# A graph network with expert and attention layers: the first input tile gets a transfer of its own

## What was changed

The first transfer of x held tiles 0 and 1 and stood behind the three bias loads. Now tile 0 is a transfer of its own right behind the edge lists. SyncE waits until it has landed before it issues tile 1 and Wr. Tiles 2 and 3 are issued behind the nine bias copies instead of ahead of Wr. ScalarE waits for tiles 0 and 1 one by one.

```diff
             sp.dma_start(dst_i, a["dst"].rearrange("(g e) -> g e", e=EG)).then_inc(edges_in, 16)
+            x_tiles = a["x"].rearrange("(t p) n -> p t n", p=ROWS)
+            sp.dma_start(regA[0:ROWS, 0:1, :], x_tiles[:, 0:1, :]).then_inc(x_first, 16)
             for i, n in enumerate(("bl0", "bl1", "b2")):
                 sp.dma_start(bias_c[:, i, :], a[n].rearrange("(p j) -> p j", j=FC)).then_inc(bias_in, 16)
-            x_tiles = a["x"].rearrange("(t p) n -> p t n", p=ROWS)
-            sp.dma_start(regA[0:ROWS, 0:2, :], x_tiles[:, 0:2, :]).then_inc(x_first, 16)
             sp.dma_start(wA[:, :, :], w_view(a["Wl0T"])).then_inc(sage0_in, 16)
-            sp.dma_start(regA[0:ROWS, 2:4, :], x_tiles[:, 2:4, :]).then_inc(x_second, 16)
+            sp.wait_ge(x_first, 16)
+            sp.dma_start(regA[0:ROWS, 1:2, :], x_tiles[:, 1:2, :]).then_inc(x_first, 16)
             sp.dma_start(wB[:, :, :], w_view(a["Wr0T"])).then_inc(sage0_own_in, 16)
             sp.wait_ge(bias_cut_set, 4)
             sp.wait_ge(bias_zero, 1)
             for r in range(3):
                 for i in range(3):
                     sp.dma_start(biases[32 * r:32 * r + 1, i, :], bias_cut[:, r, i, :]).then_inc(bias_set, 16)
+            sp.dma_start(regA[0:ROWS, 2:4, :], x_tiles[:, 2:4, :]).then_inc(x_second, 16)
             sp.dma_start(regA[0:ROWS, 4:TILES, :], x_tiles[:, 4:TILES, :]).then_inc(x_in, 16)
...
                 o, rows_ = norm_x[0:ROWS, :], regA[0:ROWS, t, :]
-                if t == 0:
-                    act.wait_ge(x_first, 16)
+                if t < 2:
+                    act.wait_ge(x_first, 16 * (t + 1))
                 elif t == 2:
                     act.wait_ge(x_second, 16)
```

## The computation

```python
edge_index = jnp.stack([src, dst])
x = x + sage_sage(layernorm(x), edge_index)      # two SAGE layers
x = x + product_key_experts(layernorm(x))
x = x + gin(layernorm(x), edge_index)
x = x + grouped_query_attention(layernorm(x))    # one of three options, by a router

def sage_conv(x, src, dst, Wl, bl, Wr):
    msg = x[src]
    summed = segment_sum(msg, dst, num_segments=1250)
    cnt = segment_sum(ones, dst, num_segments=1250)
    mean = summed / maximum(cnt, 1.0)[:, None]
    return mean @ Wl.T + bl + x @ Wr.T
```

## Baseline

| what | value |
|---|---|
| time, median of 3 runs | 1034.22 us (1033.82 to 1034.62) |
| the profiled execution's own time | 1034.22 us |
| its span | 1032.2 us |
| TensorE busy | 971.6 us (94%) |
| VectorE busy | 666.7 us (65%) |
| ScalarE busy | 452.0 us (44%) |
| VectorE busy from 60 to 108 us | 48.00 of 48.00 us |
| TensorE busy from 60 to 108 us | 48.00 of 48.00 us |
| DMA in the first 25.8 us | 141 GB/s |

### Profiler output for the unedited kernel

How to read it: one execution, slowest core, us unless ns; L and a number is a source line. 1 busy time by engine, 2 the same in 40 slices (tenths; PEclk the granted TensorE clock), 3 DMA queues, 4 the chain that set the end, 5 groups by cost and what they waited for, 6 DMA issues and landing times.

```text
span 1032.2 us, 21553 instructions
## 1 busy us (share of the span) xinstructions
PE 971.6 (94%) x7340; PEld 702.6 (68%) x7340; DVE 666.7 (65%) x1954; ACT 452.0 (44%) x1034; POOL 212.2 (21%) x357
## 2 busy tenths in 40 slices
PE   4999998979999999897999889999999999999997
PEld 2555566657777777586878645547888888888885
DVE  6999662499999999990132354406676666766663
ACT  5545311144555555554211333315555555555552
POOL 3111000155666666774000000000000000000000
PEclk9999999999999999998999989999999999999999
DMA  5600100000000000210000053100000000000000
GB/s 141 170 2 1 51 12 1 12 12 12 11 10 10 10 10 11 94 67 2 2 1 2 1 156 67 41 10 1 2 10 11 10 10 0 10 10 10 10 0 20
DMA packets 23404, 26.29 MB, mean 25 GB/s; under 512 B 7751, under 2 KB 14151, under 8 KB 23345
## 3 DMA queue, kind: packets, MB, share of 16 engines
q1 hardware_dynamic: 23345, 25.48, 9.0%
HBM read 19.06 MB, written 2.56 MB: 21 GB/s over the span
## 4 chain that ended last, share of the span: by engine, by line
PE 67%; DVE 22%; issue 5%; ACT 3%; DMA 1%; POOL 1%; DVEq 1%; SPq 0%; POOLq 0%; ACTq 0%
PE ps L1765 11%; PE ps L2083 9%; PE ps L2066 8%; PE ps L1991 7%; DVE i L1389 5%; PE ps L2041 5%; PE ps L1772 4%; PE ps L2042 4%; PE ps L1785 4%; DVE work L1419 4%; DVE v L1387 4%; PE ps L1661 3%; DVE z L1417 3%; PE ps L1672 3%; DVE work L1391 2%
## 5 line engine op out<-in xcount | busy, mean ns | idle before, releaser
L1091 ACT ACTIVATE adj<-ps,nmax 125x226 f32<-125x226 f32 (+3 forms) x160 | 123.7, 779 | 103.6 <-DVE nmax L1554 89.6
L1554 DVE TENSOR_REDUCE nmax<-ps 125x1 f32<-125x1250 f32 x80 | 115.7, 1447 | 32.0 <-PE ps L2042 31.0
L2066 PEld LDWEIGHTS ps<-ident,adj 125*125 125x125 f32 x800 | 118.4, 187 | 17.7 <-issue 0.8
L2066 PE MATMUL ps<-ident,adj 125*125 125x125 f32 x800 | 128.1, 274 | 0.7 <-DVE regB L1570 0.3
L812 POOL COPY adj<-rinv 125x512 f32<-125x512 f32 x10 | 6.2, 616 | 426.9 <-DVE rinv L1592 426.9
L1765 PE MATMUL ps<-wD,colB 128*125 128x512 f32 x200 | 91.2, 599 | 1.7 <-DVE colB L1587 0.9
L2041 PE MATMUL ps<-adj,regA 128*125 128x512 f16 (+2 forms) x240 | 84.8, 353 | 1.3 <-ACT adj L1091 1.2
L2042 PE MATMUL ps<-adj,regA 128*125 128x512 f16 (+2 forms) x240 | 81.0, 338 | 0.0
L1765 PEld LDWEIGHTS ps<-wD,colB 128*125 128x125 f32 x200 | 36.1, 188 | 44.7 <-issue 44.7
L1389 DVE FIND_INDEX8 i<-v,work 125x8 uint32<-125x256 f32 x160 | 64.0, 419 | 0.0
L1387 DVE MAX8 v<-work 125x8 f32<-125x256 f32 x160 | 55.3, 412 | 10.6 <-ACT work L932 10.6
(11 more groups left out here) (267 smaller groups left out, 2115.7 us busy)
## 6 DMA issues: line engine op xcount, KB each, us to landing
xres<-in_x SPq DMA_DIRECT2D x10, 250.0 KB
out_x<-adj SPq DMA_DIRECT2D x10, 250.0 KB
adj<-adj SPq DMA_DIRECT2D x8, 208.5 KB, 4.1
regA<-in_x SPq DMA_DIRECT2D x1, 1500.0 KB
wA<-in_Wl0T SPq DMA_DIRECT2D x1, 1024.0 KB, 12.5
wB<-in_Wr0T SPq DMA_DIRECT2D x1, 1024.0 KB, 18.0
wC<-in_Wl1T SPq DMA_DIRECT2D x1, 1024.0 KB, 16.3
wD<-in_Wr1T SPq DMA_DIRECT2D x1, 1024.0 KB, 18.9
```

Source lines behind the costliest of these rows:

```text
L1091: nc.scalar.activation(probs[h % 2][:, lo:hi], psScore(h % 2)[:, lo:hi], ACT.Exp, bias=nmax[0:ROWS, h:h + 1], accum_out=psum_p[0:ROWS, i, ...
L1554: nc.vector.tensor_reduce(nmax[0:ROWS, h:h + 1], psScore(h % 2), X, ALU.max, negate=True).then_inc(a_max, 1)
L2066: last = tr(psTP[bank][:, ROWS * (k - lo):ROWS * (k - lo + 1)], probs[h % 2][:, ROWS * k:ROWS * (k + 1)], idr)
```

## Expected

The first input load was taken to bound the first 20 us; the transposes could gain at most 3.4 us, leaving about 3.0 us after small losses: 1034.2 - 3.0 = 1031.2 us, range 1029.9 to 1033.6 us.

## On the chip

The edit hardly moved the run time (-0.29%).

| kernel | median | runs | lowest to highest |
|---|---|---|---|
| before | 1034.33 us | 7 | 1033.69 to 1035.13 |
| changed | 1031.01 us | 7 | 1030.29 to 1032.79 |

The ratio is 0.9971, with a 95% interval from 0.996 to 0.9982: 1.9 to 4.1 us less. The profiled execution of the changed kernel is the slowest of its seven, 1032.79 us with a span of 1030.3 us, 1.9 us shorter than the span before; the six others had spans of 1028.2 to 1029.8 us.

A forecast was written before the change was run, and what follows sets the result against it.

The forecast's parts named there:

- What bounds the start: First 20 us: the first input load, 500 KB issued at 2.79 us and landing 10.20 us later, holds the kernel.
- an earlier start rides through: Counting loop, about 10.3 us per tile: an earlier start passes to the end; nothing behind waits for a fixed time.
- VectorE busy without a gap: From the first tile's transposes through the counting loop: TensorE and VectorE both busy without a gap, about 10.3 us per tile.
- When the first tile lands: Start: 250 KB alone behind the edge lists lands near 7.5 us; normalization starts at 8.7 us, 4.3 us earlier.
- the few tenths later that the prediction allowed for: Start of the queue: loading the first tile's 250 KB may push the edge lists back by some tenths.
- What holds the transposes back: First transposes: TensorE works through the edge lists up to 13.39 us, so they gain at most 3.4 us.
- The first weights: Start: 12.5 us from issue, sharing with less than before; landing estimated at 13 to 15 us, when they are needed.
- The tiles moved to the rear: Tiles 2 and 3 behind the bias copies: tile 2 must land by about 28.9 us, expected near 25 us.
- the feared late landing at 34 us: Strongest slower case: pair leaves at 22 us, third transposes 2.1 us late, 1036.3 us; chance of slower 0.06.

## Afterwards

### Why the prediction came out as it did

**The time.** Forecast were 1031.2 us and a gain of 3.0 us; measured were 1031.01 us and a ratio of 0.9971 (0.996 to 0.9982), with the kernel before at 1034.33 us. The total came out, but two terms of the sum were off, and what made up for them was not forecast: that part of the agreement is luck.

**What made the kernel faster.** The main cause is the size of the first transfer. It held two tiles, 500 KB, and ScalarE could start on the first tile only when both had landed, at 13.01 us. With that transfer cut into two of one tile each, and nothing else changed, ScalarE started at 10.20 us, the first transposes came 2.87 us earlier, and the kernel took 1031.22 us beside 1033.74 us (0.9975, 0.9965 to 0.9986). The whole change, timed twice, gave 0.9971 and 0.9976. As the change stands, its other two parts give nothing that can be measured: without the wait in the queue the kernel took 1031.84 us beside 1031.43 us with it, and with the tile behind the bias loads again it took 1031.18 us. The early place pays when GpSimd clears its part of the counts ahead of its wait for the biases: with that edit the kernel took 1029.69 us.

**What bounds the start, and that an earlier start rides through.** The prediction said that the first load holds the kernel in the first 20 us, and that the counting loop and all behind it would pass an earlier start on. This held. The prediction also had VectorE busy without a gap from the first transposes on, and that is not so: in the kernel before VectorE was busy for 0.11 us from 20 to 22 us and for 0.00 us from 22 to 24 us, while TensorE was busy for all four. The loop passes the start on all the same. In eight profiles the time from the start of the aggregation to the end is 907.9 to 908.6 us, whether the aggregation starts at 119.86 or at 124.36 us.

**When the first tile lands.** Forecast was 7.5 us; ScalarE read it at 9.55 us, so its start came 3.46 us earlier and not 4.3 us. This term was mis-sized by 2 us. The edge lists, which stand ahead of the tile in the queue, were there at 7.00 us (6.50 us before, the few tenths later that the prediction allowed for), and the tile was read 2.55 us behind them. The Trainium skill, page "DMA: Bandwidth & Descriptors", section "Why a DMA increments its semaphore by 16 and not by 1", lets a load from this queue use the largest number of DMA engines, up to 16, that divides its rows. That would be 5 for a tile of 125 rows and 2 for an edge list of 34 rows, an estimate from the page; no run here shows which engines carried what.

**What holds the transposes back.** This is the step that failed. The prediction named TensorE's work on the edge lists, up to 13.39 us, as the bound, and left GpSimd out. In the changed kernel the edge lists were done at 11.89 us, and the bound was GpSimd: the biases, now behind the first tile, reached it at 10.14 us, it cleared its part of the counts until 13.37 us, and only then took the step of the normalization for which ScalarE had been waiting for 2.27 us (0.42 us before). So of the 3.46 us that the tile came earlier 1.85 us were given back, and the transposes came 1.60 us earlier. With the clearing moved ahead of the wait for the biases the wait fell to 0.35 us and the kernel took 1029.69 us; the same move in the kernel before changed nothing (1034.23 us, ratio 1.0002). Timeline of the kernel before, the same last step of the normalization:

```profile
...
15.99 0.72 ACT L871 ACTIVATE norm_x<-norm_x,ln_s 125x512 f32<-125x512 f32 x1 [0.42 <-POOL ln_s L657]
...
```

**Why the edge lists were done sooner.** Before, VectorE's subtraction on the edge lists ran beside GpSimd's clearing. Timeline of the kernel before, the clearing and the subtraction:

```profile
...
8.21 2.26 POOL L649 MEMSET adj<- 128x2588 f32 x1
8.24 2.56 DVE L1146 TENSOR_SCALAR xs<-xs 34x625 f32<-34x625 f32 x1
...
```

It took 2.56 us; where GpSimd clears at another time it took 0.54 us, in the changed kernel and in the two kernels with the earlier clearing. The Trainium skill, page "SBUF — State Buffer", section "SBUF: two separate sides", has GpSimd and VectorE share a port pair that, when VectorE runs in a mode with two ports, one of them holds for a whole instruction; the trace agrees, for the subtraction ended 0.33 us after the clearing (10.80 and 10.47 us), though no run here shows the mode. The prediction took 13.39 us from rows in which this collision was contained. In the changed kernel the collision is not gone but falls on a later step of VectorE: beside the clearing, which ends at 13.37 us, the step that starts at 12.54 us (L1171) took 0.93 us, where it took 0.24 us in the kernel before.

**The first weights.** Forecast were 13 to 15 us; they landed at 12.1 us, ahead of their use at 17.01 us. They cost nothing.

**The tiles moved to the rear.** The prediction wanted tile 2 by 28.9 us and expected it near 25 us. ScalarE read it at 24.71 us, and in a second profile at 25.44 us after a wait of 1.39 us; the third transposes came at 33.87 and 33.10 us instead of 35.66 us. The pair was issued at 16.98 us and not at 22 us, and the feared late landing at 34 us did not come.

**Why the sum still came out.** Up to the transposes the change gained 1.60 us in the first profile and 1.59 us in the second, half of what was forecast. The rest came behind them, by nothing that the prediction named, and not in every execution: the spans are 1.9 and 3.3 us shorter. In the second, TensorE left its slow phase sooner (four products and the counts behind them took 3.51 and 0.65 us instead of 3.75 and 1.16 us), and the aggregation began 0.78 us earlier than in the first; 0.6 us more came behind the start of the aggregation, and for that the runs show no cause. From the first transposes to the end this profile needs 1013.7 us, and the seven others of all kernels 1015.0 to 1015.7 us. That the unprofiled executions went the same way is likely by their spans (1028.2 to 1029.8 us), but not shown, and why TensorE left its slow phase sooner stays open.

### What to carry to other kernels

Give the first data that an engine waits for a transfer of its own size: here ScalarE waited for both tiles of the transfer, and what was issued behind the first tile did not slow it. Before small loads are moved behind a larger one, look at what waits for them on every engine, and follow that engine's program to the next step that the chain needs. A bound read from a row holds only as long as nothing in that row was itself a collision that the change takes away.

### What was not expected of the hardware

TensorE ran slowly at first while its granted clock read 1.00. Busy time by stretch in the first profile of the change (stretch, its length, busy us and count of PE, PEld, DVE, ACT and POOL, then granted clock, DMA share, GB/s):

```profile
...
16.00:18.00 2.00, 1.24 (x4) 0.51 (x3) 2.00 (x10) 1.65 (x5) 0.00 (x0) 1.00 0.39 22
...
24.00:26.00 2.00, 2.00 (x16) 1.27 (x14) 2.00 (x7) 1.94 (x6) 0.00 (x0) 1.00 0.33 127
...
```

The four products that began in the first of these stretches, at 17.01 us, took 3.75 us; four of the same shape that began in the second, at 24.61 us, took 1.96 us; the ratio of 1.9 is close to that of the two clock levels, 2.4 and 1.2 GHz, but the granted clock is 1.00 in both. Ahead of the slow products TensorE had stood idle but for a few transposes. When the slow phase ends differs between executions of one kernel: with the first products at 17.01 and 17.02 us, the counts behind them took 1.16 us in one profile and 0.65 us in the other. The Trainium skill, page "TensorE: Matmul & The Clock Gate", section "Part 1: The HAM clock gate", says that the number of slow matmuls at the start varies from run to run of the same kernel; these two profiles agree.
